# Three routers with the tokens as the stationary operand, expert picks by maxima, slot tables filled by GpSimd, and second weights fetched earlier, in a nine-layer tower

### What is the reference?

```python
# layer f0: 8 experts of 256 x 256, one expert for each token
logits = xf @ Wg + bg
idx = jnp.argmax(jax.nn.softmax(logits, axis=-1), axis=-1)
y = jnp.einsum('tei,eih->teh', gelu(jnp.einsum('th,ehi->tei', xf, W1) + b1), W2) + b2
out = y[token, idx]
...
# layer f2: 16 experts of 256 x 128, two of four groups, then four experts, beside a shared expert
scores = jax.nn.sigmoid(x2 @ gate_w.T)
...
# layer f3, the last: 8 experts of 256 x 1024, two experts for each token
topk_values, topk_indices = jax.lax.top_k(x @ router_w.T, 2)
topk_weights = jax.nn.softmax(topk_values, axis=-1)
out = sum over the two picks of topk_weights * (gelu(x @ w1.T + b1) @ w2.T + b2)
```

### Which lines change?

In `route` the tokens are the stationary operand and the router's weights stream past (8 or 16 columns), so that logits land with the tokens on partitions. f0 and f3 do it in two halves, and VectorE picks from the first half while TensorE makes the second. The first expert is picked by a maximum, an equality and a weighting that favours the lower number; the second by the same after the first is pushed to -3e38. f2 keeps its ranking. In `assign_slots` the two products of each chunk are GpSimd's. The second weights are fetched in f0 while its layer norm runs, and in f3 at the start of the convolution layer ahead of it, into a buffer of an outer layer.

```diff
 def route(...)
-                for u in range(NU + 1):
-                    ...
-                            ins = nc.tensor.matmul(logit_ps[u % 2][:, 0:UNIT], wg_sb[:, k, :], xT[:, k, u * UNIT:(u + 1) * UNIT],
+                for g in range(PARTS):
+                    for t in range(group(g).start, group(g).stop):
                         for k in range(KC):
+                            ins = nc.tensor.matmul(v_ps[g][:, t - group(g).start, :], xT[:, k, t * TT:(t + 1) * TT], wg_sb[:, k, :],
                                                    start=(k == 0), stop=(k == KC - 1))
-                            ins = nc.tensor.transpose(v_ps[:, (u - 1) * UT + t, :], logitT[:, (u - 1) % 2, t * TT:(t + 1) * TT],
-                                                      ident[0:E, 0:E])
...
+class PickFirst:
+    PARTS, loads, squash = 2, 0, None
+    def first_of(self, nc, st, v, w, g, top, hot):
+        wide = list(v.shape)
+        is_top, most = w["is_top"][:, g, :], w["most"][:, g]
+        st.then(nc.vector.reduce_max(top, v, AX.X))
+        st.then(nc.vector.tensor_tensor(is_top, v, top.unsqueeze(2).broadcast_to(wide), ALU.is_equal))
+        st.then(nc.vector.tensor_tensor(is_top, is_top, w["back"][:].unsqueeze(1).broadcast_to(wide), ALU.mult))
+        st.then(nc.vector.reduce_max(most, is_top, AX.X))
+        st.then(nc.vector.tensor_tensor(hot, is_top, most.unsqueeze(2).broadcast_to(wide), ALU.is_equal))
...
 class PickTop2
+        self.first_of(nc, st, mine, w, g, w["top"][:, g], hot)
+        nc.vector.tensor_tensor(w["fall"][:, g, :], mine, w["top"][:, g].unsqueeze(2).broadcast_to(wide), ALU.subtract).then_inc(asked, 1)
+        st.then(nc.vector.scalar_tensor_tensor(out=rest, in0=hot, scalar=self.FAR, in1=mine, op0=ALU.mult, op1=ALU.add))
+        self.first_of(nc, st, rest, w, g, w["top2"][:, g], hot2)
+        st.then(nc.vector.scalar_tensor_tensor(out=rest, in0=hot, scalar=2.0, in1=hot2, op0=ALU.mult, op1=ALU.add))
+        nc.vector.tensor_scalar(self.ranks[:, g, :], rest, -1.0, 2.0, ALU.mult, ALU.add)
+        st.then(nc.vector.tensor_tensor(hot, hot, hot2, ALU.add))
+        ... 4 more passes: weight by exp, sum, reciprocal, scale
...
 def assign_slots(...)
     on GpSimd
+                for c in range(J // CHUNK):
+                    pool.wait_ge(tile_ready, c + 1)
+                    if c >= 2:
+                        pool.nop(nofuse=True)
+                        pool.wait_ge(hot_used, c - 1)
+                    nc.gpsimd.tensor_tensor(filled[:, c % 2, :, 0, :], in_tile[:, c % 2, :, :], each(flat_ids, c, TILES), ALU.mult)
+                    nc.gpsimd.tensor_tensor(filled[:, c % 2, :, 1, :], in_tile[:, c % 2, :, :], each(part, c, TILES),
+                                            ALU.mult).then_inc(filled_ready, 1)
     on VectorE
-                    V.tensor_tensor(filled[:, c % 2, :, 0, :], in_tile[:, c % 2, :, :], each(flat_ids, TILES), ALU.mult)
-                    V.tensor_tensor(filled[:, c % 2, :, 1, :], in_tile[:, c % 2, :, :], each(part, TILES), ALU.mult)
...
 def routed_layer(...)
+                if w2_there is None:
+                    sp.dma_start(w2_sb[:], w2.rearrange("e p n -> p e n")).then_inc(w2_loaded, 16)
...
 def slot_experts(...)
-                sp.dma_start(w2_sb[:], w2.rearrange("e p n -> p e n")).then_inc(w2_loaded, 16)
...
+def convolution_and_top2_experts(core):
+    with Layer(core, "f3w") as L:
+        w2_sb, w2_loaded = L.sb("w2", [P, E, n]), L.sem("w2_loaded")
+        def w2_load(sp):
+            sp.dma_start(w2_sb[:], d["f3_w2"].rearrange("e p n -> p e n")).then_inc(w2_loaded, 16)
+        long_convolution(core, w2_load)
+        routed_layer(core, "f3", 2, PickTop2, ..., w2_there=(w2_sb, w2_loaded))
```

More of the change, by code:

```diff
@@ L594, in route_loads @@
 def route_loads(L, E):
-    return L.sb("wg", [P, KC, E]), L.sb("bg", [E, 1]), L.sem("wg_loaded")
+    return L.sb("wg", [P, KC, E]), L.sb("bg", [TT, E]), L.sem("wg_loaded")
 def start_route_loads(sp, wg_sb, bg_sb, wg, bg, loaded):
@@ L600, in start_route_loads @@
     if bg is not None:
-        sp.dma_start(bg_sb[:], bg).then_inc(loaded, 16)
+        sp.dma_start(bg_sb[:], bg.rearrange("e a -> a e").broadcast_to([TT, bg.shape[0]])).then_inc(loaded, 16)
 def route(core, name, xT, v, wg, bg, pick, beside=None, early=None):
-    nc, ident = core.nc, core.ident
+    nc = core.nc
     E = v.shape[2]
+    PARTS = pick.PARTS
     with Layer(core, name) as L:
         wg_sb, bg_sb, loaded = early if early is not None else route_loads(L, E)
-        logitT = L.sb("logitT", [E, 2, UNIT])
-        before = L.sb("before", [TT, E, E])
         work = pick.buffers(L, E)
-        logit_ps = [L.ps(f"logit_ps{s}", [E, BANK]) for s in range(2)]
-        v_ps = L.ps("v_ps", [TT, NT, E])
+        banks = [L.ps(f"v_ps{g}", [TT, BANK]) for g in range(PARTS)]
+        v_ps = [bank[:, 0:NT // PARTS * E].rearrange("p (t e) -> p t e", e=E) for bank in banks]
         table = L.sem("table")
         logit_ready = L.sem("logit_ready")
-        logitT_ready = L.sem("logitT_ready")
-        turned = L.sem("turned")
+        squashed = L.sem("squashed")
         steps = L.sem("steps")
@@ L626, in route, with group @@
         n_loads = 1 + (bg is not None) + pick.loads
+        def group(g):
+            return slice(g * NT // PARTS, (g + 1) * NT // PARTS)
         with nc.Block() as block:
@@ L639, in _ @@
             def _(pool):
[L640 to L643, removed]
+                pick.on_pool(nc, pool, work, table)
                 if beside is not None:
@@ L649, in _ @@
                 pe.wait_ge(loaded, 16 * n_loads)
-                for u in range(NU + 1):
-                    if u < NU:
-                        if u >= 2:
-                            pe.wait_ge(logitT_ready, u - 1)
+                for g in range(PARTS):
+                    for t in range(group(g).start, group(g).stop):
                         for k in range(KC):
-                            ins = nc.tensor.matmul(logit_ps[u % 2][:, 0:UNIT], wg_sb[:, k, :], xT[:, k, u * UNIT:(u + 1) * UNIT],
+                            ins = nc.tensor.matmul(v_ps[g][:, t - group(g).start, :], xT[:, k, t * TT:(t + 1) * TT], wg_sb[:, k, :],
                                                    start=(k == 0), stop=(k == KC - 1))
[L657 to L660, removed]
-                            ins = nc.tensor.transpose(v_ps[:, (u - 1) * UT + t, :], logitT[:, (u - 1) % 2, t * TT:(t + 1) * TT],
-                                                      ident[0:E, 0:E])
-                        ins.then_inc(turned, 1)
+                    ins.then_inc(logit_ready, 1)
                 if beside is not None:
@@ L668, in _ @@
             def _(act):
[L669 to L681, removed]
+                for g in range(PARTS):
+                    if pick.squash is not None:
+                        act.wait_ge(logit_ready, g + 1)
+                        nc.scalar.activation(v[:, group(g), :], v_ps[g], pick.squash).then_inc(squashed, 1)
+                    if pick.asks_act:
+                        act.wait_ge(act_asked, g + 1)
+                        pick.on_act(nc, work, group(g)).then_inc(act_ready, 1)
                 if beside is not None:
@@ L689, in _ @@
                 dve.wait_ge(loaded, 16 * n_loads)
-                dve.wait_ge(turned, NU)
-                st.then(nc.vector.tensor_copy(v[:], v_ps[:]))
-                pick.run(nc, dve, st, v, before, work, act_asked, act_ready)
+                pick.prepare(nc, st, work)
+                for g in range(PARTS):
+                    mine = v[:, group(g), :]
+                    if pick.squash is not None:
+                        dve.wait_ge(squashed, g + 1)
+                    else:
+                        dve.wait_ge(logit_ready, g + 1)
+                        if bg is not None:
+                            st.then(nc.vector.tensor_tensor(mine, v_ps[g], bg_sb[:].unsqueeze(1).broadcast_to(list(mine.shape)),
+                                                            ALU.add))
+                        else:
+                            st.then(nc.vector.tensor_copy(mine, v_ps[g]))
+                    pick.run(nc, dve, st, v, work, group(g), act_asked, act_ready, g)
 def rank_of(nc, st, v, before, gt, ge, rank):
@@ L706, in rank_of, with load, tables, on_pool @@
     st.then(nc.vector.reduce_sum(rank.rearrange("p t e -> p (t e)"), gt, AX.X))
-class PickTop1:
-    loads, asks_act, on_logits = 0, False, None
-    def __init__(self, ranks=None):
+class PickFirst:
+    PARTS, loads, squash = 2, 0, None
+    def load(self, sp, w, loaded):
+        pass
+    def tables(self, L, E):
+        return dict(back_i=L.sb("back_i", [TT, E], I32), back=L.sb("back", [TT, E]), is_top=L.sb("is_top", [TT, NT, E]),
+                    top=L.sb("top", [TT, NT]), most=L.sb("most", [TT, NT]), hot=L.sb("hot", [TT, NT, E]))
+    def on_pool(self, nc, pool, w, table):
```

(108 more changed lines are left out.)

### What did one profiled run look like?

The page is one execution under the profiler, slowest core; times in us unless marked ns, Lnnn a source line. Parts: engine busy times, 40 slices in busy tenths (PEclk is TensorE's granted clock), DMA queues, the critical chain, the costliest instruction groups (busy, mean ns, idle before and its releaser), DMA issues. The chain is left out here.

```text
span 3569.8 us, 60077 instructions
## 1 busy us (share of the span) xinstructions
PE 3020.8 (85%) x20300; PEld 2136.6 (60%) x20301; DVE 1802.7 (50%) x3147; ACT 1353.0 (38%) x2240; POOL 922.4 (26%) x1048
## 2 busy tenths in 40 slices
PE   7979665699999788788888878899997873999997
PEld 4556354476776543346555555566664333899996
DVE  3244433588888656864455546144446655111111
ACT  2145323444545347642344434333334010334332
POOL 0010236456666300001222212100001440233332
PEclk9889768699999879999999989999998976999998
DMA  1000144100000000000000000000000013666665
GB/s 57 26 7 0 58 134 149 46 2 2 2 2 2 11 18 0 0 0 15 1 0 0 0 0 13 6 9 10 11 9 24 3 61 148 187 184 178 181 185 152
DMA packets 67711, 168.75 MB, mean 47 GB/s; under 512 B 11107, under 2 KB 42454, under 8 KB 57243
## 3 DMA queue, kind: packets, MB, share of 16 engines
q1 hardware_dynamic: 50301, 138.16, 11.5%
q0 software_dynamic: 17280, 28.85, 4.3%
HBM read 137.02 MB, written 34.06 MB: 48 GB/s over the span
## 5 line engine op out<-in xcount | busy, mean ns | idle before, releaser
L841 DVE SCALAR_TENSOR_TENSOR h<-f2ex_y_ps,f_sel,h 125x256 f32 x512 | 212.3, 477 | 279.6 <-PE f2ex_y_ps L799 279.1
L1369 PE MATMUL f3ex_hid_ps<-f3ex_xT,f3ex_w_now 128*128 128x128 f32 x2240 | 267.0, 278 | 17.8 <-DMA f3ex_w<-in_f_w_dram 17.1
L1369 PEld LDWEIGHTS f3ex_hid_ps<-f3ex_xT,f3ex_w_now 128*128 128x128 f32 x2240 | 266.4, 195 | 21.9 <-issue 18.3
L1381 PE MATMUL f3ex_y_ps<-f3ex_w,f3ex_hidT 128*128 x1120 | 253.2, 379 | 0.0
L787 PE MATMUL f2ex_hid_ps<-f_xT,f2ex_w 128*128 x512 | 227.9, 588 | 8.9 <-DMA f2ex_w<-in_f_w_dram 8.9
L799 PE MATMUL f2ex_y_ps<-f2ex_w,f2ex_hid 128*125 128x256 f32 x1024 | 231.5, 379 | 0.0
L799 PEld LDWEIGHTS f2ex_y_ps<-f2ex_w,f2ex_hid 128*125 128x125 f32 x1024 | 191.9, 187 | 55.1 <-ACT f2ex_hid L824 28.9
L1381 PEld LDWEIGHTS f3ex_y_ps<-f3ex_w,f3ex_hidT 128*128 128x128 f32 x1120 | 207.4, 190 | 25.4
L1453 ACT ACTIVATE f3ex_hidT<-f3ex_hid_ps,f_b 128x128 f32<-128x128 f32 x560 | 156.3, 375 | 173.2 <-PE f3ex_hid_ps L1369 172.8
L3366 DVE COPY_PREDICATED m_a<-m_inside,m_a_ps 128x1024 f32<-128x1024 int32 x128 | 193.8, 1577 | 34.8 <-PE m_a_ps L3142 34.4
L1347 POOL DMA_INDIRECT f_y_rows<-f3ex_y,f_target x70 | 111.0, 1586 | 332.1 <-DVE f3ex_y L1428 329.1
(11 more groups left out here) (616 smaller groups left out, 6550.2 us busy)
## 6 DMA issues: line engine op xcount, KB each, us to landing
f3ex_w_now<-in_f_w_dram SPq DMA_DIRECT2D x70, 1024.0 KB
f0ex_w_now<-in_f_w_dram SPq DMA_DIRECT2D x40, 256.0 KB
f3ex_w<-in_f_w_dram SPq DMA_DIRECT2D x1, 8192.0 KB, 28.9
f2ex_w<-in_f_w_dram SPq DMA_DIRECT2D x32, 128.0 KB, 2.1
f_x_rows<-f0p_keep SPq DMA_DIRECT2D x1, 4000.0 KB
m1ln_got<-f_y_rows SPq DMA_DIRECT2D x8, 500.0 KB
f_y_rows<-h SPq DMA_DIRECT2D x1, 4000.0 KB
f_x_rows<-f3p_keep SPq DMA_DIRECT2D x1, 4000.0 KB
```

The costliest lines, as they stand in the source:

```text
L841: ins = nc.vector.scalar_tensor_tensor(out=mine, in0=y, scalar=weight, in1=mine, op0=ALU.mult, op1=ALU.add)
L1369: ins = nc.tensor.matmul(hid_ps[at % 2][m // PER][:, m % PER, :], w1_now[:, at % W1_DEEP, k * F + m * P:k * F + (m + 1) * P], xT[:, at % 2 ...
L1381: ins = nc.tensor.matmul(y_ps[s][:], hidT[:, s, m, :], w2_sb[:, ds(e, 1), m * C:(m + 1) * C].rearrange("p a f -> p (a f)"), start=(m == 0) ...
```

### How fast was the old version?

| what | value |
|---|---|
| median of 3 runs | 3569.27 us (3566.11 to 3573.22) |
| the profiled execution's own time | 3571.7 us |
| its span in the trace | 3569.8 us |
| mean granted TensorE clock | 0.916 of full speed |
| busy: PE, PEld, DVE, ACT, POOL | 3020.8, 2136.6, 1802.7, 1353.0, 922.4 us |
| layer f3, end of the layer norm to the first gather | 2926.8 to 3010.2 us |

### What was expected?

A chain of single engines, without overlap, was taken to set the order in the two routed layers and third router. Terms -25 - 1 - 19 - 3 - 4 + 1.5, about -50, less a few for contention: 3522 us, range 3506 to 3540.

### Faster or slower?

New time over old: 0.9949, so faster.

Over 12 runs of each on several occasions the kernel took 3556.2 us after the change and 3571.5 us before; the ratio is 0.9949 with a 95% interval of 0.9935 to 0.9963. By the ratio that is 18 us less (13 to 23), by the two medians 15, where the forecast of 3522 us is 49 us under this median of before; the time lies outside the forecast range of 3506 to 3540.

The account below looks back on a forecast made before the run.

Parts of the forecast that it names:

- the early fetch of the second weights: Experts of f3 and f0: the waits of 17.1 and 8.3 us for the second weights go, -25 us.
- the new picks: Routers of f3 and f0: 6 and 2.5 us follow the last logit, before 15 and 12.6; -9 and -10 us.
- the logits: Three routers: 128 loads and 128 matmuls take 16 to 26 us, before 21.5; -3 us in all.
- the slot tables: Routed layers f3 and f0: 2.8 us a chunk; -3 us for eight chunks, -1 for the four smaller ones.
- The prediction's own way to the slow side: Routers and tables: logits at slow pace throughout, GpSimd 5 us a chunk; costs 13 and 20 us, ends near 3550 us.

### Why was the prediction wrong?

The kernel became 18 us faster where 49 us were forecast. Of its four parts two gave what was expected, the early fetch of the second weights (26 us) and the new picks (19 us), and two that should have saved a little cost time, the logits (18 us and 3 more behind them) and the slot tables (7 us).

The early fetch of the second weights was forecast at -25 us and is the main cause of the outcome. The experts of f3 no longer stand 17.1 us for 8 MB of weights, nor those of f0 8.3 us: the second tile's matmuls wait 0.6 us. Alone on the old kernel this part took it from 3574.2 to 3548.9 us, as much as the full change gave or more (3556.2; the two ratios' intervals overlap). The new picks, the logits and the tables together gave nothing clear of the noise. With it alone the stretches from the experts on shrank by 19.3 and 9.4 us, somewhat more than the waits, in f3 because the second tile's matmuls also ran at full clock (3.8 us instead of 6.6). The 8 MB cost the convolution beside them nothing: it and the layer norm took 179.2 us with them and 179.1 without.

The picks, experts chosen by maxima and in two halves where they had been ranked, were forecast at -9 and -10 us and were sized rightly. A pass over 128 elements takes 0.29 us, 0.32 with its step; in f3 6.2 us follow the last logit instead of 14.8, in f0 2.3 instead of 12.3. With the logits made the old way the two routers are 9.1 and 10.2 us shorter than before, so this gain is the picks' own.

The step that failed most is the price of the logits, taken as 64 products, 128 pairs of a load and a matmul, at a pace between 0.12 and 0.20 us a pair, -3 us for three routers. It was +18 us there and 3 more behind f2. TensorE does 128 loads of 125 tokens with 8 or 16 columns behind each, 0.211 us a pair, 27.0 us in every router where the old way took 20.4 (f0), 21.4 (f2) and 21.7 (f3). The prediction had read both paces from the profile and mixed them, without asking at which granted clock each was measured: the fast one, 16 pairs of the slot tables in 1.97 us, at 1.00, the slow one, 32 pairs of the experts in 6.55 us, at 0.50 for the first 5 us. Here the clock stayed low: granted 0.50 from the first pair to the last, with TensorE shown busy all the time, in all seven routers traced with 8 or 16 columns. What is in the pairs decides it: with 128 columns instead of 8, 120 of them zeros, the same 128 loads took 16.8 us in f3 and 15.7 in f0, the clock rising to 1.00 after 5.2 and 3.0 us, and the kernel 3538.0 us. With the logits made the old way and the new picks kept it took 3535.7. In f2 the shared expert follows the router and inherits the clock: its first 8 matmuls took 6.4 us after the change and 3.6 before, and the stretch to f2's experts grew by 8.8 us, 5.6 of them in the router; with the old logits all 8.8 are gone.

The second step that failed is the slot tables, forecast at -4 us and measured at +6.6. GpSimd's pass was sized rightly, 1.12 us alone against the 1.2 to 1.3 that were taken. What was wrong is that it would run beside VectorE's. Both engines' passes read two SBUF operands, and the trace shows them all but one after the other: 1.22 us of VectorE became 2.14 beside GpSimd, 1.12 us of GpSimd became 2.0. So a chunk cost about the sum of both engines' work, 4.4 us measured, more than the 3.6 of VectorE alone, whose products are faster (0.74 us). With the products back on VectorE the f3 tables took 43.96 us instead of 50.04, and the kernel 3548.4. TensorE's clock is not the cause: in two other runs GpSimd's tables in f3 still took 48.9 us at a granted clock of 0.85, and VectorE's took 44.1 at 0.83.

The sum closes: the stretches of the two routed layers and of f2's router, added up from the two traces, gave -17.6 us where -51 were forecast; of the 33 us between, 21 are the logits, 3 what follows them in f2 and 10.6 the slot tables, less 1 or so that the fetch gave beyond its forecast. The prediction's own way to the slow side named both causes, the slow pace throughout and GpSimd hindered by VectorE, but the range did not make room for both, and they came together. It put that way near 3550 us, which its own terms do not give: +13 in place of -3 and +20 in place of -4 turn its -50 into -10 or -11, about 3559 us, and 3556.2 were measured. Its 5 us a chunk were near the 4.4 measured.

What stays open is which of the many things that differ between 8 and 128 columns the clock goes by; only these two sizes and f2's 16 were seen. That all three parts in their best form would add up (VectorE tables, early weights, padded or old logits) was not tried.

### What carries over to other kernels?

Before a wide moving operand is turned into many short ones, price the weight loads at TensorE's low clock for the whole stretch, and look whether the granted clock rises; a stretch that the profile shows as fully busy stayed at half speed here, and more columns were faster than fewer (16.8 against 27.0 us). A pace taken from another stretch is worth only as much as the granted clock read beside it. Work moved from VectorE to GpSimd relieved nothing here, where both read two SBUF operands at once: add the two engines' times instead of taking the larger. And where a block begins with a transfer that nothing before depends on, ask for it a block or a layer earlier: this was a small edit, and alone it gave what the whole change gave.

### What was unexpected of the hardware?

- TensorE's granted clock stayed at 0.50 for 27 us of gapless loads and matmuls with 8 and with 16 columns, and rose to 1.00 with 128 columns, 5.2 us after the first pair in one router and 3.0 us in the other. A pair of a 125-column float32 load and its matmul took 0.211 us at the first level and 0.106 at the second.
- The low clock outlasts the stretch in which it was low. The rows after f2's router, of the shared expert in the kernel after:

```profile
2183.34 6.44 PE L1010 MATMUL f2sh_hid_ps<-f_xT,f2sh_w 128*128 x8 [0.22 <-ACTq L1033]
2191.35 1.84 PE L1010 MATMUL f2sh_hid_ps<-f_xT,f2sh_w 128*128 x4
```

  The first 8 took 0.80 us each, the next 4 0.46. The same first 8 in the kernel before, whose router ended at a granted clock of 1.00:

```profile
2181.86 3.62 PE L978 MATMUL f2sh_hid_ps<-f_xT,f2sh_w 128*128 x8
```

- VectorE and GpSimd passes with two SBUF operands each hardly overlapped: 1.22 us became 2.14, and 1.12 became 2.0.
